# Two reorderings in a four-stage transformer kernel: score maxima ahead of a down projection, and weight rounding next to its subtraction

**Trace summary.** How to read it: one execution, slowest core, us unless ns; L and a number is a source line. 1 busy time by engine, 2 the same in 40 slices (tenths; PEclk the granted TensorE clock), 3 DMA queues, 4 the chain that set the end, 5 groups by cost and what they waited for, 6 DMA issues and landing times.

```text
span 1541.3 us, 23859 instructions
## 1 busy us (share of the span) xinstructions
PE 1465.8 (95%) x9484; PEld 1005.6 (65%) x9484; DVE 1005.7 (65%) x1967; ACT 735.2 (48%) x1040; POOL 342.3 (22%) x259
## 2 busy tenths in 40 slices
PE   8999999999999977898999999999999999989998
PEld 6677777777777765444555554556666666567886
DVE  3355646464645365897778778775888888556665
ACT  4333333333333323778868877864434344432333
POOL 0021212121111122000000000001657777750001
PEclk9999999999999999999999999999999999999999
DMA  7203031213030250101101100013100000000112
GB/s 266 80 27 108 27 108 55 86 49 107 29 107 18 70 192 15 35 1 55 45 12 55 55 28 28 1 41 109 42 0 1 1 0 1 1 1 28 55 55 82
DMA packets 43904, 79.93 MB, mean 52 GB/s; under 512 B 7073, under 2 KB 14881, under 8 KB 42386
## 3 DMA queue, kind: packets, MB, share of 16 engines
q1 hardware_dynamic: 43794, 78.41, 15.0%
HBM read 53.24 MB, written 25.17 MB: 51 GB/s over the span
## 4 chain that ended last, share of the span: by engine, by line
PE 60%; issue 19%; DVE 14%; ACT 3%; POOL 3%; DMA 0%; SPq 0%; DVEq 0%; POOLq 0%; ACTq 0%
PE psum L125 12%; PE psum L127 12%; PE psum L126 12%; PE psum L1335 5%; PE psum L978 3%; DVE sm L447 3%; PE psum L985 2%; PE psum L594 2%; PE psum L1313 2%; PE psum L620 2%; PE psum L615 2%; PE psum L609 2%; DVE c_mx L1256 1%; PE psum L624 1%; PE psum L629 1%
## 5 line engine op out<-in xcount | busy, mean ns | idle before, releaser
L978 PE MATMUL psum<-early,high 128*128 128x512 fp8e4 x1024 | 234.4, 381 | 10.2 <-DVE low_r L950 4.2
L978 PEld LDWEIGHTS psum<-early,high 128*128 128x128 fp8e4 x1024 | 98.0, 98 | 132.0 <-ACT early L857 6.7
L1184 POOL TENSOR_TENSOR c_ls<-c_ls,c_pr 128x512 f32<-128x512 f32 (+2 forms) x136 | 161.7, 1189 | 57.1 <-ACT c_pr L1229 47.7
L393 POOL TENSOR_TENSOR rms<-ms,mhalf 128x16 f32<-128x16 f32 x32 | 93.1, 2911 | 364.1 <-DVE ms L456 364.1
L1229 ACT ACTIVATE c_pr<-c_sc 128x512 f32<-128x512 f32 (+2 forms) x144 | 85.2, 594 | 151.0 <-DVE c_sc L1271 134.7
L125 PE MATMUL psum<-Qh,Kh 128*128 128x512 f32 (+1 forms) x272 | 142.1, 523 | 0.0
L1335 PE MATMUL psum<-c_pr,V 128*128 128x512 f32 (+2 forms) x288 | 138.1, 565 | 3.2 <-ACT c_pr L1229 1.9
L1271 DVE TENSOR_TENSOR c_sc<-psum,c_mb 128x512 f32<-128x512 f32 (+2 forms) x144 | 92.1, 641 | 50.4 <-PE psum L127 37.6
L985 PE MATMUL psum<-high,b_act 128*128 128x512 fp8e4 x512 | 115.6, 379 | 2.4 <-DVE Ql_r L955 2.2
L125 PE MATMUL psum<-early_r,high_r 128*128 128x512 f32 x256 | 107.1, 418 | 5.2 <-DVE early_r L419 5.2
L126 PE MATMUL psum<-Ql_r,Kh 128*128 128x512 f32 (+1 forms) x272 | 105.3, 387 | 0.0
(11 more groups left out here) (230 smaller groups left out, 3238.0 us busy)
## 6 DMA issues: line engine op xcount, KB each, us to landing
low<-x_dram SPq DMA_DIRECT2D x9, 1024.0 KB, 5.6
wst<-in_L_ffn_w_gating SPq DMA_DIRECT2D x16, 512.0 KB, 4.6
xs<-in_L_attn_x SPq DMA_DIRECT2D x8, 1024.0 KB, 7.6
xt<-in_x_turned SPq DMA_DIRECT2D x7, 1024.0 KB, 4.8
x_dram<-xs SPq DMA_DIRECT2D x7, 1024.0 KB, 4.7
x_dram<-low SPq DMA_DIRECT2D x5, 1024.0 KB, 4.3
wst<-in_L_ffn_w_linear SPq DMA_DIRECT2D x16, 256.0 KB, 4.6
high<-x_dram SPq DMA_DIRECT2D x4, 1024.0 KB, 6.8
```

What stands on the lines that cost most here:

```text
L393: nc.gpsimd.tensor_tensor(rms[:, :], ms[:, :], const["mhalf"][:, 0:H], ALU.pow).then_inc(*done)
L978: last = t.matmul(out[:, h, :], w8g[:, tile + k, (2 * m + h) * P:(2 * m + h + 1) * P], x8[:, u, k, :], start=k == 0, stop=k == DC - 1)
L1184: nc.gpsimd.tensor_tensor(ls[:, i % 2, q0:], ls[:, i % 2, q0:], pr[:, g % SLOTS, q0:], ALU.add).then_inc(*L.done(*name))
```

**Old kernel.**

| what | us |
|---|---|
| median of 3 runs | 1542.72 |
| lowest and highest run | 1541.62, 1543.07 |
| the profiled execution's own time | 1543.07 |
| its span in the profile | 1541.3 |
| TensorE (PE) busy | 1465.8 (95%) |
| VectorE (DVE) busy | 1005.7 (65%) |
| ScalarE (ACT) busy | 735.2 (48%) |
| GpSimd (POOL) busy | 342.3 (22%) |
| 1018 to 1072, end of stage B: PE, DVE, ACT busy | 47.98, 30.22, 25.24 |
| 1250 to 1320, stage C, mostly block 6: PE, DVE, ACT busy | 66.69, 55.89, 29.94 |

**Task.**

```python
x = layernorm(x + L0_attn(x))     # A: chunked linear attention, 16 heads
x = layernorm(x + L0_ffn(x))      # B: gelu(x @ Wg0) * (x @ Wg1) @ Wl, operands in fp8
x = layernorm(x + L1_attn(x))     # C: below
x = layernorm(x + L1_ffn(x))      # D: base product + routed low-rank experts, top 2 of 6

# L1_attn
q, k, v = x @ Wq + bq, x @ Wk + bk, x @ Wv + bv        # one head of 128
scores = q @ k.T / sqrt(128), masked causally
out = softmax(scores) @ v @ Wo + bo
```

**Patch.** Only the plan is changed. The two first sets of `mx` and `mb` jobs of stage C go earlier in it: the four `mx` tiles from behind chunk 1 of block 7's down projection to before chunk 0, and `mb` from behind chunk 3 to behind chunk 1. The VectorE work on the output weights of stage C (`ahead`, `dve`, 1) goes from behind chunk 3 to behind `mb`, ahead of chunk 2. For the weights of stage D, the ScalarE part goes two score tiles later, from `("s", 3, 0)` to `("s", 3, 2)` and from `("s", 6, 3k)` to `("s", 6, 3k + 2)`, right ahead of the VectorE part that reads its result, whose place stays.

```diff
-        plan += part("B", ("x2", last - 1, 1), ("y", last, 1)) + part("C", None, ("mx", 0, CH - 1, 0)) + part("B", ("y", last, 1), ("y", last, CH - 1))
-        plan += [("C", ("ahead", "dve", 1))] + part("C", ("mx", 0, CH - 1, 0), ("mb", 0)) + part("B", ("y", last, CH - 1), ("VT", last - 1)) + part("C", ("mb", 0), ("bias", 0))
+        plan += part("C", None, ("mx", 0, CH - 1, 0)) + part("B", ("x2", last - 1, 1), ("y", last, 1)) + part("C", ("mx", 0, CH - 1, 0), ("mb", 0))
+        plan += [("C", ("ahead", "dve", 1))] + part("B", ("y", last, 1), ("VT", last - 1)) + part("C", ("mb", 0), ("bias", 0))
         plan += part("B", ("VT", last - 1), ("VT", last)) + part("C", ("bias", 0), ("s", 0, 1)) + part("B", ("VT", last), None)
         plan += [("D", ("ahead", "pool", 0))]
-        high_parts = {("s", 3, 0): 0, **{("s", 6, 3 * k): k + 1 for k in range(DC + 1)}}
-        low_parts = {("s", i, k + 2): n for (_, i, k), n in high_parts.items()}
+        splits = {("s", 3, 2): 0, **{("s", 6, 3 * k + 2): k + 1 for k in range(DC + 1)}}
         for job in part("C", ("s", 0, 1), ("y", last - 1, CH - 1)) + part("C", ("y", last - 1, CH - 1), ("L", last)):
             plan.append(job)
-            if job[1] in high_parts:
-                plan.append(("D", ("ahead", "act", high_parts[job[1]])))
-            if job[1] in low_parts:
-                plan.append(("D", ("ahead", "dve", low_parts[job[1]])))
+            if job[1] in splits:
+                plan += [("D", ("ahead", "act", splits[job[1]])), ("D", ("ahead", "dve", splits[job[1]]))]
```

**Outcome.** The edit cost 0.74% of the run time.

The changed kernel took 1554.56 us (median of 4 runs, 1552.56 to 1555.5) beside 1542.89 us (4 runs, 1541.62 to 1544.56) for the kernel before: a ratio of 1.0074, with a 95% interval of 1.0056 to 1.0091. It is slower by 11.7 us, where 1.6 us had been forecast, and lies outside the range.

The account below looks back on a forecast made before the run. The prediction took TensorE to bound both places, late only where its queue waits. Its terms, 0.3 + 1.2 + 0.7 - 0.6 = +1.6 us, gave 1544.3 us; it predicted 1544.2 us, between 1541.3 and 1547.2.

Parts of the forecast that it names:

- the wait: Blocks 3 and 6: VectorE waits for an exponential (0.63 us) and the rounding (0.62 us), about 1.25 us, six times.
- the slower side: Whole kernel: +1.6 us net; chances 0.24 slower, 0.70 within 0.2%, 0.06 faster.
- 0.3 us for block 3: Block 3: the one adjacent rounding and subtraction there was given 0.3 us.
- nothing for the first wait in block 6: Block 6, first pair: partly taken up by a wait that exists; no term in the sum.
- a gain of 0.6 us from the score tiles: End of stage B: with four score tiles moved ahead, the next block's projections start about 0.6 us earlier.
- the worst case of the prediction: Blocks 3 and 6: all the waits reach TensorE, giving 1549 us; no chance of its own was stated.
- 1.2 for the third: Block 6, third pair: VectorE's wait costs the full 1.2 us.
- 0.7 for the last two: Block 6, last two pairs: they meet a TensorE that has got ahead again; 0.7 us together.
- never idle from 1257 to 1292: Block 6: VectorE has no idle time from 1257 to 1292, so a delay there reaches TensorE.
- the second wait: Block 6, second pair: falls into the subtraction of 2.51 us beside a GpSimd add, which would take about 0.7 after.
- until about 1034.1: End of stage B: TensorE stands until then for the third tile; the projection starts at about 1035.0 instead of 1031.56.

Follow-up runs that it names:

- the kernel with the second edit: Against the kernel before, only ScalarE's rounding put directly ahead of VectorE's subtraction, all six parts; 1554.38 us, ratio 1.0073.
- the first edit alone: Against the kernel before, only four score tiles ahead of the last down projection, broadcast of the maxima and output weights' split earlier; 1544.87 us, ratio 1.0003.

**Why the prediction was wrong: waits that a queue makes longer, and slack that was not there.**

**The main cause.** The kernel became 11.7 us slower because ScalarE's roundings of stage D's weights were put directly ahead of VectorE's subtractions that read them, in blocks 3 and 6 of the attention stage. VectorE then stood 2.99, 1.22, 1.22, 1.22, 1.92 and 1.99 us (10.6 us in all) where it had not waited for a rounding at all, and TensorE stood for VectorE: block 3 grew by 3.88 us and block 6 by 6.07 us. With this edit alone the kernel was slower by a ratio of 1.0073 (1.0051 to 1.0095), the same as with both (1.0074); with the other edit alone the ratio was 1.0003 (0.9991 to 1.0016). With one score tile put back between rounding and subtraction, three of the six waits were gone, the others were 1.17, 0.54 and 0.76 us, and the ratio was 1.0019 (1.0008 to 1.0030).

**The mechanism was seen.** The prediction named the wait: VectorE must wait for the exponential of the tile it has just subtracted and then for the rounding, about 1.25 us. Three waits were 1.22 us. It also put the net sign on the slower side. What failed was the size: how long the waits are, how much of them reaches TensorE (with 0.3 us for block 3 that had no reason given, and nothing for the first wait in block 6), and a gain of 0.6 us from the score tiles that did not come.

**The length of the waits.** The prediction took 1.25 us six times, 7.5 us in all. In block 3 and at the last two places of block 6 ScalarE's list also holds the previous block's normalisation, pieces of 0.80 us between the exponentials. The rounding stands behind them: 2.99, 1.92 and 1.99 us. These pieces could be seen in the trace of before: the rounding of block 3 had one ahead of it and two behind it, and two score tiles later it had all three ahead. The three waits together were 3.15 us longer than the 1.25 us each of the prediction. This also made the worst case of the prediction, "if the waits all reach TensorE, it is 1549 us", too small. When only block 3's rounding was put back two tiles ahead, the kernel with the second edit got 4.15 us faster.

**How much reaches TensorE.** The prediction let 2.2 us of the waits through: 0.3 us in block 3; in block 6 nothing for the first two, 1.2 for the third, 0.7 for the last two. Measured were 3.88 us in block 3, and in block 6 1.05, 0.15, 1.98, 1.85 and 1.04 us for the five pairs, 6.07 us together. Only the second came out as forecast. The first was given no term in the sum, since a wait that exists would partly take it up. But the first wait that TensorE had in that block, 1.45 us, stands behind the second subtraction and was for VectorE, which now came later itself, so it stayed (1.25 us). The third cost more than its wait, since the subtraction behind it took 1.36 us instead of 0.68. The last two were taken to meet a TensorE that had got ahead; they cost 2.9 us.

The prediction looked for slack in VectorE's idle time and in TensorE's lead. (It also read VectorE as never idle from 1257 to 1292; there is an idle time of 0.51 us before 1261.72, which changes little.) What it left out is that VectorE also takes the row maxima of the next block, at the start of a block two for each score tile, out of three PSUM banks; these reductions stand behind the waiting subtraction, and TensorE needs their bank soon. So in block 3 TensorE stood 2.93 us for a row maximum while VectorE stood 2.99 us, and in block 6 it stood 1.09, 1.25 and 1.43 us behind the first three. With the five pairs moved to the later part of block 6, where VectorE had idle time, the block grew by 4.03 us in place of 6.07, although VectorE's waits and subtractions together took more time there than at the early places (14.1 us against 12.8 us, summed from their rows). The late pairs by themselves cost 6.4 us, as TensorE was 2.3 us ahead of the kernel before when they began; counted from the same lead the early ones cost 8.4 us (an estimate: 6.07 + 2.3). That bears out that slack matters, and that it was smaller than thought: a wait of 1.22 us with a subtraction of 1.8 us behind it is about twice what the 0.4 to 0.6 us of idle time in each of the three tiles between two pairs take up.

**The subtraction beside GpSimd.** The prediction held that the second wait would mostly fall into a subtraction that took 2.51 us beside a large GpSimd add, and that the subtraction would then take about 0.7 us. The first half was right: wait and subtraction took 1.22 + 1.35 = 2.57 us, and that pair cost 0.15 us. The subtraction itself took 1.35 us, as the add was still running: in both kernels the subtraction ended about 0.55 us behind the end of the add (1267.30 and 1266.75 before, 1274.66 and 1274.10 after). The prediction did not see the same effect at the other places: the third subtraction took 1.36 us instead of 0.68 and the fifth 1.05 instead of 0.68, since after the wait they met a GpSimd add. Over block 6, waits and subtractions came to 12.75 us where the subtractions alone had been 5.38 us: 7.4 us more on VectorE, of which 6.07 us arrived in the block's time. The Trainium skill, in "SBUF — State Buffer", section "SBUF: two separate sides", says that a VectorE operation with two SBUF inputs and a GpSimd operation that reads SBUF exclude one another for a whole instruction. The trace agrees: in the kernel before the same subtraction, with both inputs in SBUF, took 0.68 us alone and 2.51 us beside a GpSimd add of 4.57 us.

**The score tiles ahead of the projection.** The prediction gave them a gain of 0.6 us. This edit put four score tiles ahead of the last down projection; the third of them waits for VectorE to have taken the first one's row maximum. That wait was forecast as it came (TensorE would stand until about 1034.1; it stood until 1035.36 in a run that was 1.35 us late by then), but the clock was not reckoned with: after the wait of 4.24 us TensorE was granted 0.50 for a stretch of 3.3 us, and the 16 matmuls of the projection took 4.74 us instead of 3.63. From the transposes before to the transposes behind, the first edit alone took 0.85 us more instead of 0.6 less. That the whole kernel was then no slower than before (ratio 1.0003) is because block 3 took 0.95 us less: the low stretch of about 3.3 us that it has in the kernel before was not there. Whether the earlier low stretch is the reason, no run here shows. The Trainium skill, in "TensorE: Matmul & The Clock Gate", section "HAM oscillation — how this bites in real kernels", tells of matmul bursts that start at the low clock after each long wait. The trace agrees with its 0.50 behind the 4.24 us. With only the two tiles moved that need no freed bank, the longest wait there was 1.78 us, the projection kept its 3.63 us, and the kernel was faster, by a ratio of 0.9978 (0.9967 to 0.9988). In this kernel the spread of the maxima and the output weights' split also kept their old places, but the difference stands before they come: from the first transposes to the transposes behind the projection's first chunk it took 7.56 us, with all four tiles ahead 12.31 us, and in the kernel before 7.57 us. So it was the third tile's wait for VectorE, with the low clock behind it, that ate the gain.

**What the clock adds in block 3.** The 3.88 us are not all waiting. Wait and subtraction on VectorE grew by 2.99 + 0.80 - 0.61 = 3.18 us. TensorE then ran 6.7 us at 0.50 in that block, the kernel before about 3.3 us. How the rest divides was not measured by itself. A block 3 without any low stretch, in the kernel with the first edit alone, took 34.65 us and with one, in the kernel before, 35.60 us. An estimate from these: the second 3.3 us at the low level cost some 0.95 us more, and 3.18 + 0.95 is near the 3.88 us.

**What stays open.** 1.35 us of the difference of the two spans lie ahead of the first changed instruction, where the granted clock was 0.86 instead of 0.91 between 550 and 610 us. All kernels have the same order there and some were late by as much, also the one that was faster than before, so this is not counted as an effect of the change. The kernel before itself ran between 1542.0 and 1548.0 us in 23 runs, with mean granted clocks from 0.991 down to 0.986; why is open. How wait and clock share block 3's growth exactly is open too.

**What to carry to other kernels.**

When two engines' lists are coupled by hand, price a producer placed right ahead of its consumer by everything that stands ahead of it in its own list, the slow pieces of other work too, and not by its own duration. Then ask which operations stand behind the waiting one in the consumer's list, and which of them frees the scarcest buffer of the bounding engine: that one sets the slack, not the operand that is needed last. To fill a wait of the bounding engine, move only work that does not itself wait for the engine that is late: with two of the four tiles moved the kernel was 0.2% faster, with all four it gained nothing.

**What the runs showed of the hardware that was not expected.**

- The low clock came behind waits of quite different lengths: behind 4.24 us at the end of stage B (0.50), behind 2.93 us in block 3 of the changed kernel (0.50 for 6.7 us), and in the kernel before in a stretch (0.52 from 1129.4 to 1132.7) that follows a wait of 1.80 us. The row of the last one, from the windows view of the kernel before:

```profile
1129.40:1132.70 3.30, 3.30 (x10) 2.61 (x11) 0.69 (x1) 0.94 (x2) 0.00 (x0) 0.52 0.00 0
```

  The same wait of 1.80 us in the changed kernel (it ends at 1131.57) had no low stretch behind it:

```profile
1131.50:1141.00 9.50, 6.50 (x27) 4.47 (x27) 5.00 (x9) 5.17 (x9) 3.17 (x3) 1.00 0.01 2
```

  And in the kernel with the five adjacent pairs in block 6 alone the clock was low (0.54 from 1263 to 1266.5) where the last wait had been 1.10 us, ended at 1260.90; the changed kernel had nearly the same wait (1.09 us) and kept the full clock. So in these traces the length of the wait just before does not tell by itself whether the clock falls.

- The idle time shown before a matmul can be less than what it costs. At 1297.95 in the changed kernel 0.96 us are shown, but the matmul before it had started 1.47 us earlier (1296.48) where 0.23 us is the spacing of the same pair without a wait (1294.41 and 1294.64). So waits are better priced from the start of one instruction to the start of a later one.
